# A decoder layer on one core: the first turn in another order, with identity products ahead of some TensorE steps

**Profiler page.** The page is one execution under the profiler, slowest core; times in us unless marked ns, Lnnn a source line. Parts: engine busy times, 40 slices in busy tenths (PEclk is TensorE's granted clock), DMA queues, the critical chain, the costliest instruction groups (busy, mean ns, idle before and its releaser), DMA issues.

```text
span 1579.8 us, 42228 instructions
## 1 busy us (share of the span) xinstructions
PE 1501.6 (95%) x16902; PEld 1195.2 (76%) x16902; DVE 863.8 (55%) x1754; ACT 981.1 (62%) x1732; POOL 1129.7 (72%) x956
## 2 busy tenths in 40 slices
PE   4479999999999999999999999999999999999996
PEld 3357787878777787887877777777777877788775
DVE  3245564745557464565746556574555647456543
ACT  2345766666676666667656675765657566566753
POOL 4556786857678686776868677686867868576776
PEclk7579999999999999999999999999999999999998
DMA  4311121211112021120202112021211212111110
GB/s 107 108 48 30 37 49 34 58 29 49 43 28 57 28 60 33 46 47 26 59 28 56 37 43 50 21 64 29 52 35 37 48 35 57 29 42 42 28 40 21
DMA packets 145334, 69.93 MB, mean 44 GB/s; under 512 B 90866, under 2 KB 126708, under 8 KB 145140
## 3 DMA queue, kind: packets, MB, share of 16 engines
q1 hardware_dynamic: 143904, 66.80, 16.7%
q10 hardware_dynamic: 1236, 0.44, 0.1%
HBM read 55.35 MB, written 11.83 MB: 43 GB/s over the span
## 4 chain that ended last, share of the span: by engine, by line
PE 90%; ACT 4%; issue 3%; POOL 2%; DVE 1%; ACTq 0%; DMA 0%; POOLq 0%; DVEq 0%
PE ring L598 15%; PE ring L600 14%; PE ring L599 14%; PE y_ps L598 8%; PE y_ps L600 7%; PE y_ps L599 7%; PE pair L532 7%; PE pair L441 6%; PE pair L450 2%; ACT big L671 1%; PE pair L562 1%; PE pair L568 1%; PE pair L580 1%; PE pair L550 1%; PE pair L470 1%
## 5 line engine op out<-in xcount | busy, mean ns | idle before, releaser
L1099 POOL TENSOR_TENSOR hL<-sh,hH 128x512 fp32r<-128x512 f32 x512 | 658.0, 1290 | 278.9 <-ACT hH L781 275.8
L794 ACT ACTIVATE sh<-ring 128x512 f32<-128x512 f32 x512 | 305.9, 597 | 428.6 <-PE ring L600 427.8
L996 DVE TENSOR_TENSOR sh<-sh,ring 128x512 f32<-128x512 f32 x512 | 348.6, 681 | 332.4 <-PE ring L600 229.2
L598 PE MATMUL ring<-x2H,wH 128*128 128x512 f32 x1024 | 425.5, 416 | 4.7 <-DVE x2L L946 3.7
L600 PE MATMUL ring<-x2H,wL 128*128 128x512 f32 x1024 | 400.8, 391 | 0.7 <-issue 0.7
L599 PE MATMUL ring<-x2L,wH 128*128 128x512 f32 x1024 | 400.3, 391 | 0.0
L781 ACT CAST hH<-sh 128x512 fp32r<-128x512 f32 x512 | 313.8, 613 | 2.1 <-DVE sh L996 1.0
L598 PEld LDWEIGHTS ring<-x2H,wH 128*128 128x128 f32 x1024 | 192.8, 188 | 47.1 <-issue 7.4
L600 PEld LDWEIGHTS ring<-x2H,wL 128*128 128x128 f32 x1024 | 192.7, 188 | 43.7 <-issue 1.1
L599 PEld LDWEIGHTS ring<-x2L,wH 128*128 128x128 f32 x1024 | 193.3, 189 | 37.4 <-issue 4.4
L598 PE MATMUL y_ps<-hH,wH 128*128 128x512 f32 x512 | 216.1, 422 | 3.3 <-POOL hL L1099 2.1
(11 more groups left out here) (130 smaller groups left out, 1630.8 us busy)
## 6 DMA issues: line engine op xcount, KB each, us to landing
cwb<-cwd SPq DMA_DIRECT2D x128, 256.0 KB, 3.3
x_in<-in_x SPq DMA_DIRECT2D x16, 256.0 KB, 3.0
v_loc<-vS SPq DMA_DIRECT2D x64, 64.0 KB, 1.7
Vst<-v_loc SPq DMA_DIRECT2D x128, 32.0 KB, 1.9
out<-yo SPq DMA_DIRECT2D x16, 256.0 KB, 3.9
v_atr<-vS SPq DMA_DIRECT2D x48, 64.0 KB, 2.0
Vst<-v_loc SPq DMA_DIRECT2D x192, 8.0 KB, 1.8
Vst<-v_atr SPq DMA_DIRECT2D x128, 24.0 KB, 1.8
```

The source lines that it names most:

```text
L598: nc_pe.matmul(dst, wH[(slice(None), *w)][:, a:a + P], rh, start=start, stop=False)
L794: sc.activation(sh[:, n % 4, :], ring[2 * (NCH * f + n) % 3][:, :], ACT.Silu).then_inc(silu_ready, 1)
L996: ve.tensor_tensor(sh[:, n % 4, :], sh[:, n % 4, :], ring[(2 * (NCH * f + n) + 1) % 3][:, :], ALU.mult)\
L1099: po.tensor_tensor(hL[:, n % 4, :], sh[:, n % 4, :], hH[:, n % 4, :].bitcast(F32), ALU.subtract)\
```

**Timings so far.**

| what | value |
|---|---|
| time, median of 3 runs | 1582.34 us |
| profiled execution: its time, its span | 1581.66 us, 1579.8 us |
| TensorE busy, whole span | 1501.6 us (95%) |
| TensorE busy, 200 to 1500 us | 1292.93 of 1300 us, granted clock 1.00 |
| TensorE busy, 20 to 40 us | 9.77 of 20 us, granted clock 0.58 |
| TensorE busy, 40 to 60, 60 to 80, 80 to 100 us | 6.22, 11.45, 8.91 of 20 us each, granted clock 0.50 |
| granted clock, 98 to 100, 100 to 102, 102 to 104 us | 0.50, 0.60, 1.00 |
| DMA traffic, 40 to 60 us | 154 GB/s, against 42 GB/s from 200 to 1500 us |

**Task.**

```python
# x: (64, 128, 128), ctx_768: (64, 77, 96), all float32
x = layernorm(x + attn(x))           # 16 heads of 8; in chunks of 16 tokens, and again on every third token
x = layernorm(x + xattn(x, ctx_768)) # cross-attention, one head of 128, 77 keys
x = layernorm(x + ffn(x))            # 8 experts of 128 -> 512 -> 128, each on every token

def ffn(x):
    g = einsum('bsh,ehf->ebsf', x, w_gate)
    u = einsum('bsh,ehf->ebsf', x, w_up)
    y = einsum('ebsf,efh->ebsh', silu(g) * u, w_down)
    return einsum('ebsh,bse->bsh', y, cw)      # cw from two softmaxes over the experts
```

**Patch.** The first turn alone is put in another order; later turns are as before but for the count that one wait goes by.

- SyncE loads the constants with a semaphore of their own, then x and the context of turn 0, then the five bias columns. ScalarE asks for `wqT`, `wkT`, `wvT` ahead of `woT`, and runs a copy of one column before its first step.
- TensorE transposes x as soon as it is there. The bias products come after these transposes, the bias copies on ScalarE after its copies of the transposed tiles, and only GpSimd's `xb` and the first expert product still wait for them.
- VectorE expands the queries of sequences 1 and 3 of the first turn, and GpSimd those of 0 and 2.
- ScalarE issues the first turn's eight loads of `Vst` from `v_atr`, at its step `exps` 0; SyncE issued them at chunks 6 and 7.
- The 24 weight pieces are put at chosen chunks (`FILL`).
- In the first turn TensorE multiplies the identity by itself, 512 columns to a product: one product ahead of each of the score steps 1, 2 and 3, three ahead of the first step of weights by values and one ahead of each of the next three pairs, three ahead of `x1t`, four ahead of `x2t`, two at the end. These are 18 products, whose output nothing reads.

```diff
+FILL = {}
+for _n, _k in ((0, 3), (1, 1), (4, 3), (8, 1), (11, 4), (13, 4), (16, 2), (17, 2), (18, 1), (20, 1), (21, 1), (22, 1)):
+    _at = sum(map(len, FILL.values()))
+    FILL[_n] = tuple(range(_at, _at + _k))
...
-                if not run_ffn and n < PIECES:
-                    run_att("piece", (n,))
+                if not run_ffn:
+                    for m in FILL.get(n, ()):
+                        run_att("piece", (m,))
...
         def _(sp):
-            for dst, src in ((cs[:, :], cst[:, 0:C_KEEP]),
-                             (cols[:, 0:1], bq), (cols[:, 1:2], bk), (cols[:, 2:3], bv),
...
+                        elif which == "A" and first:
+                            return
...
             sp.sem_inc(out_stored, 16)
+            sp.dma_start(cs[:, :], cst[:, 0:C_KEEP]).then_inc(cs_in, 16)
             load(0)
+            for n, src in enumerate((bq, bk, bv, bxq, bxk)):
+                sp.dma_start(cols[:, n:n + 1], src.rearrange("(p a) -> p a", a=1)).then_inc(params_in, 16)
             for n in range(4):
                 load_piece(n)
...
         def _(pe):
-            pe.wait_ge(params_in, 16 * 17)
-            pe.wait_ge(dve_setup, 1)
-
-            nc_pe.matmul(bias_ps[:, 0:P], bv2[:, 0:1].broadcast_to([P, P]), woT[:, :], start=True, stop=False)
-            nc_pe.matmul(bias_ps[:, 0:P], ones, rows[:, 0:P], start=False, stop=True)
-            nc_pe.matmul(bias_ps[:, P:2 * P], ones, rows[:, P:2 * P], start=True, stop=True).then_inc(pe_bias, 1)
-            pe.wait_ge(bias_ready, 1)
+            pe.wait_ge(cs_in, 16)
+
+            def biases():
+                pe.wait_ge(params_in, 16 * 16)
+                pe.wait_ge(dve_setup, 1)
+                ...
+
+            def keep_warm(n):
+
+                for _ in range(n):
+                    nc_pe.matmul(ring[2][:, :], ident, ident.unsqueeze(1).broadcast_to([P, T, P]), start=True, stop=True)
...
                         ins.then_inc(pair_done[PAIR["xt"]], 1)
+                        if first:
+                            biases()
...
                     elif name == "sc":
                         b, = args
-                        pe.wait_ge(qbd_ready, T * g + b + 1)
+                        if first and b:
+                            keep_warm(1)
+                        if first and b % 2:
+                            pe.wait_ge(qbd_vector, b // 2 + 1)
+                        else:
+                            pe.wait_ge(qbd_ready, b // 2 + 1 if first else T * g - 1 + b)
...
                     elif name == "av":
 
                         p, phase, h = args
+                        if first and h == 0:
+                            keep_warm(1 if p or phase else 3)
...
                     elif name == "x1t":
+                        if first:
+                            keep_warm(3)
...
                     elif name == "x2t":
+                        if first:
+                            keep_warm(4)
...
             walk("PE", None, run_att(0, first=True))
+            keep_warm(2)
             pe.wait_ge(piece_lo, PIECES)
+            pe.wait_ge(bias_ready, 1)
...
         def _(act):
-            act.wait_ge(params_in, 16 * 17)
-            act.wait_ge(dve_setup, 1)
-
+            act.wait_ge(pause_ready, 1)
+            sc.copy(idle[:, :], pause[:, :])
...
                         ins.then_inc(ctxT_ready, 1)
+                        if first:
+                            act.wait_ge(params_in, 16 * 16)
+                            act.wait_ge(dve_setup, 1)
+                            act.wait_ge(pe_bias, 1)
+                            sc.copy(bias_o[:, :], bias_ps[:, 0:P])
+                            sc.copy(bias_x[:, :], bias_ps[:, P:2 * P]).then_inc(bias_ready, 1)
...
                     elif name == "exps":
                         p, = args
+                        if first and p == 0:
+                            act.wait_ge(atr_out, 16 * DIL)
+                            for half in range(WIN):
+                                for y in range(QUAD):
+                                    act.dma_start(*dilated_rows(half, y)).then_inc(vatr_in, 16)
...
         def _(dve):
+            ve.memset(pause[:, :], 0.0).then_inc(pause_ready, 1)
...
+            def expand(b):
+
+                n = SBLK * WIN
+                ve.tensor_tensor(Qbd[:, b % 2], Qr[:, b, 0:SBLK].rearrange("p j (s k) -> p (j s) k", s=WIN)
+                                 .unsqueeze(2).broadcast_to([P, n, QUAD, CHUNK]),
+                                 headq.unsqueeze(1).unsqueeze(3).broadcast_to([P, n, QUAD, CHUNK]),
+                                 ALU.mult).then_inc(qbd_vector, 1)
...
                         ins.then_inc(k_ready, 1)
+                        if first:
+                            dve.wait_ge(q_ready, 1)
+                            expand(1)
                     elif name == "sm":
                         p, = args
                         dve.wait_ge(pair_done[PAIR[f"sc{p}"]], done_at(f"sc{p}", g))
+                        if first and p == 0:
+                            expand(3)
...
         def _(pool):
-            pool.wait_ge(bias_ready, 1)
...
                     if name == "xt":
+                        if first:
+                            pool.wait_ge(bias_ready, 1)
...
                         b, = args
+                        if first and b % 2:
+                            return
```

More of the change, by code:

```diff
@@ L133 @@
 NCW = 2
+FILL = {}
+for _n, _k in ((0, 3), (1, 1), (4, 3), (8, 1), (11, 4), (13, 4), (16, 2), (17, 2), (18, 1), (20, 1), (21, 1), (22, 1)):
+    _at = sum(map(len, FILL.values()))
+    FILL[_n] = tuple(range(_at, _at + _k))
+assert sum(map(len, FILL.values())) == 24
 DVE_ATT_LINKS = 23
@@ L232, in build_decoder @@
         bst = sb("bst", [P, T, 6])
-        pause = sb("pause", [P, 1])
+        pause, idle = sb("pause", [P, 1]), sb("idle", [P, 1])
         mv = sb("mv", [P, T, 2])
@@ L256, in build_decoder @@
         x_loaded, ctx_loaded, out_stored = sem("x_loaded"), sem("ctx_loaded"), sem("out_stored")
-        dve_setup, pe_bias, bias_ready, act_setup = sem("dve_setup"), sem("pe_bias"), sem("bias_ready"), sem("act_setup")
+        dve_setup, pe_bias, bias_ready, pause_ready = sem("dve_setup"), sem("pe_bias"), sem("bias_ready"), sem("pause_ready")
+        cs_in, qbd_vector = sem("cs_in"), sem("qbd_vector")
         piece_hi, piece_lo = sem("piece_hi"), sem("piece_lo")
@@ L295, in walk, with dilated_rows @@
                             run_att(name, args)
-                if not run_ffn and n < PIECES:
-                    run_att("piece", (n,))
-        def no_ffn(n, place):
-            pass
+                if not run_ffn:
+                    for m in FILL.get(n, ()):
+                        run_att("piece", (m,))
+        def dilated_rows(s, y):
+            at = CHUNK * (QUAD * s + y)
+            return (Vst[at:at + CHUNK, NLOC:NLOC + DIL, :, y, :].rearrange("p j b c -> p (j b) c"),
+                    v_atr[:, :, CHUNK * s:CHUNK * (s + 1), BLK * y:BLK * (y + 1)].rearrange("r b k c -> k (r b) c"))
         def keys(view, j, s):
@@ L371, in step @@
                             else:
-                                sp.dma_start(Vst[own, NLOC:NLOC + DIL, :, y, :].rearrange("p j b c -> p (j b) c"),
-                                             v_atr[:, :, CHUNK * s:CHUNK * (s + 1), cut]
-                                             .rearrange("r b k c -> k (r b) c")).then_inc(vatr_in, 16)
+                                sp.dma_start(*dilated_rows(s, y)).then_inc(vatr_in, 16)
                     elif name == "cs":
@@ L428, in _ @@
             nc_pe = nc.tensor
-            pe.wait_ge(params_in, 16 * 17)
-            pe.wait_ge(dve_setup, 1)
-            nc_pe.matmul(bias_ps[:, 0:P], bv2[:, 0:1].broadcast_to([P, P]), woT[:, :], start=True, stop=False)
-            nc_pe.matmul(bias_ps[:, 0:P], ones, rows[:, 0:P], start=False, stop=True)
-            nc_pe.matmul(bias_ps[:, P:2 * P], ones, rows[:, P:2 * P], start=True, stop=True).then_inc(pe_bias, 1)
-            pe.wait_ge(bias_ready, 1)
+            pe.wait_ge(cs_in, 16)
+            def biases():
+                pe.wait_ge(params_in, 16 * 16)
+                pe.wait_ge(dve_setup, 1)
+                nc_pe.matmul(bias_ps[:, 0:P], bv2[:, 0:1].broadcast_to([P, P]), woT[:, :], start=True, stop=False)
+                nc_pe.matmul(bias_ps[:, 0:P], ones, rows[:, 0:P], start=False, stop=True)
+                nc_pe.matmul(bias_ps[:, P:2 * P], ones, rows[:, P:2 * P], start=True, stop=True).then_inc(pe_bias, 1)
+            def keep_warm(n):
+                for _ in range(n):
+                    nc_pe.matmul(ring[2][:, :], ident, ident.unsqueeze(1).broadcast_to([P, T, P]), start=True, stop=True)
             def run_att(g, first=False):
@@ L659, in _ @@
             sc = nc.scalar
-            for dst, src in ((woT[:, :], WoT), (wqT[:, :], WqT), (wkT[:, :], WkT), (wvT[:, :], WvT),
```

(12 more changed lines are left out.)

**After the run.** Run time went down by 0.67%.

The changed kernel takes 1571.55 us (median of 4 runs, 1569.66 to 1573.35) against 1582.34 us: ratio 0.9933, 95% interval 0.9916 to 0.995. The profiled execution took 1570.4 us, its span is 1568.6 us against 1579.8 us. TensorE is busy for 1517.0 us (before 1501.6): the identity products take 22.2 us, and everything else 6.8 us less than before.

What follows compares the result with a forecast made beforehand. The prediction took a serial chain ahead of the first expert product, at 96.58 us, as the bound. Start 4, scores and values 2.5, clock 2.5 and 2 sum to 11 us: 1571.3 us, 8 times in 10 between 1563 and 1578.

Steps and rivals of the forecast that it cites:

- a turn that starts earlier ends earlier by as much: From about 97 us on, TensorE is busy without a break, so an earlier start carries over whole to the end.
- The start: First query product, at 16.38 us: with x transposed while the parameters land, it starts 4 us earlier.
- some 12.3 us: Forecast start of the first query product, behind three bias products that begin at about 10.27 us and take about 2.
- Scores and values: First product of weights and values, at 45.48 us though its weights are there at 42.47: another 2.5 us gained.
- They stop being last: The `Vst` loads, issued by ScalarE with fewer weight pieces ahead of GpSimd's steps, no longer arrive last before the values.
- The identity products take some of it back: Identity products between the score steps cost part of the scores-and-values gain, so only 2.5 us is added.
- The middle of the values: The stretch of value products broken by gaps put down to issue: left as it is, no gain forecast.
- The clock: First turn's long products at full clock: 2.5 us on the chain behind the values, 2 at the first expert products.
- some 10: About 10 us of half-clock long products on the chain behind the values; half at full clock saves 2.5 us.
- the query product that the forecast read as half clock: A first-turn long product taking 2.08 us against 1.02 for the same form later, taken as half clock.
- The way to a slower kernel that was named: Clock stays at half, and about half the identity products stand before ready steps: near 1594 us; slower given 0.06.
- the 18 that were named: Size of that slower case in us: a gain of 6.5 us turned into a loss of some 12.

Runs made afterwards that it cites:

- the order alone: The changed kernel without any of its 18 identity products, the first turn's order kept as changed: 1572.66 us, ratio 0.9939.
- the start alone: The kernel before with x loaded ahead of the bias columns and transposed ahead of the biases, no identity products: 1576.88 us, ratio 0.9968.
- the small products: The changed kernel with its 18 identity products cut from 512 columns to 16: 1575.21 us, ratio 0.9955.

**Why the prediction was right, and which of its terms were not.**

The total was right: 1571.3 us forecast, 1571.55 measured. The cause is the order of the first turn. Without any identity product the changed kernel takes 1572.66 us, the same within the intervals (ratios 0.9939 and 0.9933), and turn 1's query product starts 10.05 us earlier than before. The 18 identity products as placed give nothing on top of it in the first turn: with them turn 1 starts 8.41 us earlier, 1.64 us less.

That the total came out to within a microsecond is in part luck. The forecast held that a turn that starts earlier ends earlier by as much, and put the whole 11 us into the first turn. Of the 11.2 us between the two profiled spans only 8.41 are there at turn 1, the sum of the terms as measured (5.46 + 0.04 - 1.72 + 4.63); the other 2.8 come from later turns, which the forecast had at nothing. Without them the kernel would have taken some 1574 us (an estimate, 1582.34 less 8.41). Nor did a turn's start carry over whole elsewhere: with the order alone turn 1 starts 10.05 us earlier and the kernel is 8.15 us faster, with the start alone 6.18 and 3.93.

The terms one by one follow. "The values" are the 544 small products of attention weights and values; behind them come a copy on ScalarE, the output product `wo` and the residual sum on VectorE.

- **The start, forecast 4 us, measured 5.46.** The mechanism held: x is transposed while the parameters land. What was off is the size, "some 12.3 us" for the first query product, which kept the old start of the bias products, 10.27 us. They started at 9.08, since the parameters landed 1.2 us sooner, and the query product followed at 10.92. The kernel before with the start alone changed took 1576.88 us, for 1580.81 beside it, and its 5.5 us reached the first expert product whole.
- **Scores and values, forecast 2.5 us, measured 0.04.** The values started 5.50 us earlier, no more than the start gave. "They stop being last" was right for the `Vst` loads: with these on SyncE again and no products, the values start at 39.13 us and the trace names the loads; with them on ScalarE, at 37.53, and the weights are last. These 2.5 us (7.95 less 5.44) are there in the order alone. "The identity products take some of it back" was the step that failed: they took all. The product ahead of score step 1 held that step for 2 us at half clock, 24.91 to 26.9 us, while its queries were ready; the values wait for the weights that come out of it.
- **The middle of the values, left as it was, became 1.72 us longer** (15.38 to 17.10 us from the first value product to the copy behind them); with the order alone it became 1.82 us shorter. Identity products between the values made them 3.5 us longer than the order alone (17.10 us for 13.56), and 4.2 us when cut to 16 columns (17.71 us), so shortening them does not bring the time back. The gaps put down to issue stand about 127 products apart, which with their weight loads is some 254 instructions. With the order alone three of them fall into the 544 products, 5.97 us in all; with the small products a fourth does, ahead of the last five, 8.85 us in all. These 2.9 us and the 1.6 us of three small products are about the 4.15 us that the values lost there. With the products in full the gaps are 4.86 us and the three products 5.0 us. The profile's instruction queue moved 2.21 MB in 135 packets, 16 KB each, and each of these gaps ends 1.2 to 1.5 us after one of them landed. The Trainium skill, in "Runtime: NRT & Kernel Launch", section "Instruction fetch mechanics", says that instructions come in blocks of 16 KiB, 256 instructions, and that the cost of crossing one is "mostly hidden". The packets and the distance of the gaps agree; here a gap with no identity products in the run cost 1.8 to 3.1 us and was not hidden. No run moved the blocks by anything but such products.
- **The clock, forecast 2.5 and 2 us, measured 4.63 in all.** Here the sum was right and its two parts were not. Ahead of the first expert product it is 3.90 us for 2.5 (2.17 from the copy behind the values to the residual sum, 1.73 from there on): the products behind the values take 16.2 us in the kernel before, not some 10. From the first expert product to turn 1 it is 0.73 us for 2: the first expert products do start at the full clock, 0.47 us for 0.76, but the clock is at 0.50 again from 90 to 92 us. That it is the clock is shown by the products cut to 16 columns, which give none of it back (35.94 us from the residual sum to turn 1; 35.95 without products, 32.43 with only the nine that stand ahead of `x1t`, ahead of `x2t` and at the end). The Trainium skill, in "TensorE: Matmul & The Clock Gate", Part 1, has the half clock as the default state, which activity lifts; the trace agrees, at 0.50 from 30 to 100 us in the kernel before, while TensorE waits again and again, and at 1.00 from 102 us, behind work without a break from 96.58. Not explained is the query product that the forecast read as half clock: it took 2.08 us at 16.38 us, where the profile shows 1.00.

The way to a slower kernel that was named, products in front of steps that were ready, did happen, ahead of scores and values. It held the residual sum behind the values back by 3.81 us (59.63 us, against 55.82 with no products), not by the 18 that were named. With only the nine late products, those from `x1t` on, the kernel takes 1565.99 us, ratio 0.9901 (0.9885 to 0.9918): turn 1 starts 13.40 us earlier than before, as these bring the clock and hold up nothing.

**The later turns, and what stays open.** Of the 2.8 us that later turns gave, 2.26 come about between the router products of turns 1 and 15. A quiet turn takes 92.88 us; some take 93.2 to 96.1. The waits of TensorE from 110 to 1480 us, longest first (columns: engine, line, waited for, us in total, times, longest), in the kernel before:

```profile
PE pair L532 <- issue: 3.2, 4, 1.1
PE ring L598 <- ACT sh L794: 1.0, 1, 1.0
PE ring L600 <- issue: 0.7, 1, 0.7
```

and in the kernel after:

```profile
PE pair L554 <- issue: 1.9, 2, 1.1
```

In the four profiles with identity products, small ones among them, the turns from 1 to 15 take 2.4 to 3.3 us more than quiet turns would; in the four without, 5.3 to 8.9 (in the highest of these the clock also fell, to 0.50 from 1360 to 1362 us). From turn 1's query product to the end it takes 1475.0 to 1476.4 us with such products and 1478.0 to 1481.8 without. Small and full products do it alike, so it is not the clock. That would be most of the 3.5 us (1577.32 for 1580.81 us) that the products alone, put into the kernel before, gained without starting turn 1 earlier.

These waits are for instructions. In the eight profiles TensorE stops 42 times for longer than 0.1 us between 110 and 1480 us, and each time it goes on 1.2 to 1.6 us after a 16 KB packet of the instruction queue landed; such a packet lands only every 11 us or so. That holds for the wait above that is put down to ScalarE, too. That the added instructions shorten these waits by moving where the blocks are cut is argued, not shown: no run shifted the stream in another way, there is one profile of each kernel, and the runs of the kernel after alone spread over 3.7 us.

**What to carry to other kernels.**

When a pipeline runs without a break behind a serial prologue, look for what the prologue's first step waits for and does not need: here that gave about half of the gain (a ratio of 0.9968 alone, 0.9933 for the whole change). Work put on an idle engine to keep its clock up belongs where the trace shows a wait longer than the work itself, and not inside long runs of tiny instructions. A sum that comes out right should still be checked term by term, since one part of this change hid what another cost.

**What the runs showed of the hardware that was not expected.**

GpSimd was slowed while VectorE worked beside it on operands in SBUF. The expansion of the queries moved to VectorE, and beside it one subtraction of a weight piece took 2.25 us for the usual 1.25; from the timeline of the kernel after:

```profile
14.07 2.49 POOL L1139 TENSOR_TENSOR wL<-sh,wH 128x512 fp32r<-128x512 f32 x2
17.63 1.21 DVE L885 TENSOR_TENSOR qo<-qv,cs 128x1024 f32<-128x1024 f32 x1
17.72 2.25 POOL L1139 TENSOR_TENSOR wL<-sh,wH 128x512 fp32r<-128x512 f32 x1 [1.16 <-ACT wH L813]
19.92 1.18 POOL L1106 TENSOR_TENSOR qo<-qv,cs 128x256 f32<-128x256 f32 x2
```

It began 0.09 us behind VectorE's expansion and ended 1.13 us after it, as if it had waited for its end. The first score step's queries stand behind it on GpSimd, so about a microsecond is lost there: that step starts at 21.16 us, and at 19.94 in the kernel that has the changed start but leaves the expansion to GpSimd. At the second expansion both engines lost time:

```profile
26.99 4.72 POOL L1139 TENSOR_TENSOR wL<-sh,wH 128x512 fp32r<-128x512 f32 x3
28.84 1.74 DVE L885 TENSOR_TENSOR qo<-qv,cs 128x1024 f32<-128x1024 f32 x1 [5.63 <-PE pair L454]
```

The expansion took 1.74 us for 1.21 beside a piece that had begun before it, and the next piece 2.25 us again. Beside VectorE's transposes, and its subtractions with one operand in PSUM, a piece took the usual 1.26 to 1.28. The Trainium skill, in "SBUF — State Buffer", section "SBUF: two separate sides", says that the two engines share a pair of ports, and that when VectorE reads two inputs from SBUF and GpSimd reads SBUF too, whichever starts first holds the pair for the whole instruction; the rows agree with that.

Blocks of instructions were not free: in a run of 544 tiny products TensorE stopped about every 127 of them for 1.8 to 3.1 us, and went on 1.2 to 1.5 us after the next 16 KB packet of instructions had landed. A few products added to such a run cost more than their own time: with three identity products of 0.61 us between the value steps a fourth stop fell into the run, and the values took 4.15 us longer (17.71 for 13.56 us).
